# The v, out1 and rank products moved in front of the scores in each head pair's step

## The chip, the cores and the metric

The kernel runs on one core of one Trainium2 chip. The core has five engines that run side by side and wait for each other through semaphores: TensorE (PE, with its weight loads as PEld), VectorE (DVE), ScalarE (ACT), GpSimd (POOL) and SyncE (SP). The metric is the device time of one execution in microseconds (us); lower is better. Products are written into PSUM (eight banks of 128 x 512 floats); all else lies in SBUF.

## The reference, cut to what matters

Eight sequences of 256 tokens and width 256 go through one cross-attention block and one routed feed-forward block:

```
x = x + attn(layernorm(x), ctx)
    xn = layernorm(layernorm(x)) * gamma + beta
    q, k, v = xn @ w_q, ctx @ w_kv         # 16 heads of 64
    out = softmax(q k^T / 8) v, per head; out @ w_out + b_out; times tanh(gate)
x = x + ffn(layernorm(x))                  # argmax of 4 logits chooses one expert per token
    relu(x @ We1[e] + be1[e]) @ We2[e] + be2[e]
```

All of it is float32. The kernel reaches that precision in most products by splitting each operand into a high and a low part and adding three products of the parts (`three`).

## The kernel before, in words

The span has a start (loading and splitting weights), an attention stage of eight batches (one sequence each) and an expert stage. Only the attention stage is touched. A batch has eight steps, `hp` 0 to 7, one for each pair of heads; the pair's running number is `u = 8 * batch + hp`. The attention stage is software-pipelined by hand: in the step of pair `u` PE does, in this order,

1. in some steps the transposes of a whole input: `transposes` of the next context (`pc`, step 0), of the next normalised input `xn` (`px`, step 3), of the feed-forward input `xf` (`tf`, step 5), or the `router` product (`lg`, step 6);
2. `transpose_p` of pair `u - 1`: eight transposes of the normalised softmax values (called "the transposes of p" below, line 1198);
3. `scores` of pair `u + 1`: twelve pairs of matmuls that use half of the array's rows each (line 1186);
4. in steps 2 to 7 one more product, called X below: `out1` (the second half of the output projection of the batch before, step 2), `v1a` and `v1b` (steps 3, 4), `v0a` and `v0b` (steps 5, 6: the values of the next heads), `rank` (step 7: places of tokens in the experts' lists);
5. `attend` of pair `u - 1`: eight matmuls that use half of the array's columns (line 1210), then in step 1 `out0`;
6. `project_qk` of pair `u + 4`: twelve matmuls (lines 1148 to 1150).

All of 1's products and all of 4's share one PSUM bank, `m_ps`. Each of them is a "job" with a running number: it waits until VectorE (or what follows it) has emptied the bank of the job before, counted by `m_free`, and announces itself by `m_done`.

The other engines follow orders of their own, also written by hand. VectorE in a step: `x_affine` (step 3), `x_low` (step 4), `xf_evacuate` (step 5) or `logits` (step 6); `out_low` of pair `u - 2`; the two `maxima` of the scores of pair `u + 1` (line 846); `qk_low`; the first `inverse_sums` (line 853); `v_evacuate` (line 827) or `ranks`; the second `inverse_sums`; `residual` (line 835, steps 1 and 2: it empties the bank of `out0` or `out1`); then in step 2 `norm_c` (line 776, which makes `xn`) and `ffn_norm_a` (lines 767 and 771), in step 3 `ffn_norm_b`, in step 6 `choose` (lines 892 to 898, which makes `hot`), in step 7 `places`. ScalarE in a step: `out_high`, the two evacuations of the transposes of p, `qk_high`, four `exponentials` (line 635), of which each of the two `inverse_sums` needs two. GpSimd multiplies the softmax values by the inverse sums (`normalise`, line 494) behind each `inverse_sums`.

The chain that one set of scores starts is therefore: `scores`, `maxima`, `exponentials`, `inverse_sums`, `normalise`, and one whole step later the transposes of p. In VectorE's queue everything that stands behind the second `inverse_sums` of a step comes after that step's scores.

Of the kernel before, what the change touches and what calls it, by code (L numbers as in the profile page):

```python
# [21 lines left out]
HP = H // 2  # L22
# [5 lines left out]
QS = 4  # L28
# [10 lines left out]
def attention_and_routed_ffn(nc, x, ctx, gamma, beta, w_q, w_kv, w_out, b_out, gate,  # L39
# [3 lines left out]
    with es:  # L43
# [181 lines left out]
        def wait(eng, s, value):  # L225

            if not (isinstance(value, int) and value <= 0):
                eng.wait_ge(s, value)
# [11 lines left out]
        def job(b, name):  # L240

            if isinstance(b, int):
                lists = [BEFORE, FIRST] + [JOBS] * (B - 2) + [LAST, AFTER]
                return sum(len(l) for l in lists[:b + 1]) + lists[b + 1].index(name)
            return len(BEFORE) + len(FIRST) + len(JOBS) * (b - 1) + JOBS.index(name)
# [9 lines left out]
        def wv_ap(w, dc, half):  # L255
            c = (CV + 2 * dc + half) * CH
            return w[:, c:c + CH]
# [28 lines left out]
        def q_of(w, slot, j, t):  # L286
            c = 2 * slot * S + t * P
            return w[half(j), c:c + P]

        def k_of(w, slot, j):  # L290
            c = (2 * slot + 1) * S
            return w[half(j), c:c + S]
# [21 lines left out]
        def is_first(b):  # L314
            return isinstance(b, int) and b == 0

        def is_last(b):
            return isinstance(b, int) and b == B - 1
# [822 lines left out]
        def _(pe):  # L1141
            mm = nc.tensor.matmul

            def three(outp, terms, first=True, final=True):

                n = len(terms)
                for k, (lh, ll, rh, rl) in enumerate(terms):
                    mm(outp, lh, rh, start=first and k == 0, stop=False)  # L1148
                    mm(outp, lh, rl, start=False, stop=False)  # L1149
                    last = mm(outp, ll, rh, start=False, stop=final and k == n - 1)  # L1150
                return last
# [11 lines left out]
            def project_v(jb, hf, kt, par):  # L1163
                wait(pe, m_free, jb)
                s = [slice((par * DC + c) * S + kt * P, (par * DC + c) * S + (kt + 1) * P) for c in range(DC)]
                three(m_ps[:, :], [(ct_hi[:, s[c]], ct_lo[:, s[c]], wv_ap(w_hi, c, hf), wv_ap(w_lo, c, hf))
                                       for c in range(DC)]).then_inc(m_done, 1)

            def transposes(jb, src):

                wait(pe, m_free, jb)
                for t in range(TB):
                    for c in range(DC):
                        last = nc.tensor.transpose(m_ps[:, c * S + t * P:c * S + (t + 1) * P],  # L1174
                                                   src[:, t * D + c * P:t * D + (c + 1) * P], ident[:, :])
                last.then_inc(m_done, 1)

            def scores(u, slot):

                pe.wait_ge(qk_lo, u + 1)  # L1180
                wait(pe, exp_done, 2 * u)
                parts = ((qk_hi_sb, qk_hi_sb), (qk_hi_sb, qk_lo_sb), (qk_lo_sb, qk_hi_sb))
                for t in range(TB):
                    for n, (qw, kw) in enumerate(parts):
                        for j in range(2):
                            last = mm(s_ps[j][:, t * S:(t + 1) * S], q_of(qw, slot, j, t), k_of(kw, slot, j),  # L1186
                                      start=(n == 0), stop=(n == 2))
                            if t == TB - 1 and n == 2:
                                last.then_inc(s_done, 1)

            def transpose_p(u, par, j):
                pe.wait_ge(norm_done, 2 * u + j + 1)
                wait(pe, pt_done, 2 * (u - 1) + j + 1)
                slot = 2 * par + j
                for t in range(TB):
                    for kt in range(TB):
                        c = (slot * TB + t) * S + kt * P
                        last = nc.tensor.transpose(t_ps[j][:, kt * S + t * P:kt * S + (t + 1) * P],  # L1198
                                                   p_sb[:, c:c + P], ident[:, :])
                last.then_inc(t_done, 1)  # L1200
# [22 lines left out]
            def project_out(jb, t, p):  # L1223
                wait(pe, m_free, jb)
                project_out_pairs(m_ps, t, p, 0, HP).then_inc(m_done, 1)

            def router(jb):

                wait(pe, m_free, jb)
                for t in range(TB):  # L1230
                    for c in range(DC):
                        last = mm(m_ps[:, t * E:(t + 1) * E], xt_f[:, c * S + t * P:c * S + (t + 1) * P],  # L1232
                                  wr_c[:, c * E:(c + 1) * E], start=(c == 0), stop=(c == DC - 1))
                last.then_inc(m_done, 1)

            def rank(b, jb):

                wait(pe, m_free, jb)
                pe.wait_ge(hot_done, b + 1)
                mm(m_ps[:, 0:TB * E], upper[:, :], hot[:, :], start=True, stop=True)  # L1240
                mm(m_ps[:, TB * E:2 * TB * E], ones_pp[:, :], hot[:, :], start=True, stop=True).then_inc(m_done, 1)
# [20 lines left out]
            def body(b, p, b_half):  # L1262
                first, last = is_first(b), is_last(b)

                def next_context():

                    pe.wait_ge(c_sem, 16 * (b + 2))
                    transposes(job(b, "pc"), c_in[:, :])

                for hp in range(HP):  # L1270
                    u = 8 * b + hp
                    if hp == 3 and not last:
                        pe.wait_ge(xn_done, b + 2)
                        transposes(job(b, "px"), xn[:, :])
                    if hp == 0 and not (first or last):
                        next_context()
                    if not first:
                        if hp == 5:
                            pe.wait_ge(xf_done, b)
                            transposes(job(b, "tf"), xf[:, :])  # L1280
                        if hp == 6:
                            router(job(b, "lg"))
                    if not (first and hp == 0):
                        transpose_p(u - 1, (hp + 1) % 2, 0)
                        transpose_p(u - 1, (hp + 1) % 2, 1)
                    if not (last and hp == HP - 1):
                        scores(u + 1, (hp + 1) % QS)
                    if hp == 0 and first:
                        next_context()
                    if hp == 2 and not first:  # L1290
                        project_out(job(b, "out1"), 1, 1 - p)
                    if hp == 7 and not first:
                        rank(b - 1, job(b, "rk"))
                    if hp in (3, 4):
                        project_v(job(b, f"v1{'ab'[hp - 3]}"), 1, hp - 3, p)
                    if hp in (5, 6) and not last:
                        project_v(job(b, f"v0{'ab'[hp - 5]}"), 0, hp - 5, 1 - p)
                    if hp == 1:
                        pe.wait_ge(m_free, job(b - 1, "v0b") + 1)
                    if hp == 5:  # L1300
                        pe.wait_ge(m_free, job(b, "v1b") + 1)
                    if not (first and hp == 0):
                        attend(u - 1, (hp - 1) % HP)
                    if hp == 1 and not first:
                        pe.wait_ge(ol_done, u - 1)
                        pe.wait_ge(vo_lo_done, WCH - CV)
                        project_out(job(b, "out0"), 0, 1 - p)
                    if not last or hp + AHEAD < HP:
                        nxt = hp + AHEAD >= HP
                        if hp + AHEAD == HP:  # L1310
                            pe.wait_ge(xt_done, b + 2)
                            pe.wait_ge(m_free, job(b, "pc") + 1)
                        project_qk(u + AHEAD, (hp + AHEAD) % HP, (1 - p) if nxt else p)

            batches(body, pe)

            for j in range(2):
# [113 lines left out]
```

## Time and profile before

| | |
|---|---|
| time, median of 3 runs | 602.13 us (601.97 to 604.46) |
| the profiled execution | 605.1 us, of it span 603.4 us |
| PE busy | 546.0 us (90%) |
| DVE, ACT, POOL busy | 389.9 (65%), 305.7 (51%), 250.4 us (42%) |
| mean granted TensorE clock | 0.959 |
| attention stage | about 27 to 434 us of the span |

The span is the time from the first to the last instruction. The chain that ended last is 86% PE by the page. Of a merged row of the timeline, "x8" says that eight instructions stand in it, and the second number is the time from the first one's start to the last one's end; matmuls overlap, so the distance between the starts of two groups tells what the first one costs.

### The profile page before, as it was taken

Reading aid. Unit: us, or ns where it says so; the run is one execution under the profiler, and the core shown is the slowest. Engines: PE = TensorE matmul, PEld = TensorE weight load, DVE = VectorE, ACT = ScalarE, POOL = GpSimd, SP = SyncE. Lnnn points to the kernel's source line nnn. Section 1 sums busy time; section 2 is a strip of 40 time slices with the busy share of each in tenths; the row PEclk is TensorE's granted clock in tenths of the full one; section 3 lists DMA queues with packets and bytes.
Section 4 is the critical chain, followed back from the end, with each engine's and each line's share of the span. In section 5 each row is a group of like instructions: output and inputs, shape, how many; then the busy total and the mean of one; then the engine's idle time right before and its main releaser. Section 6 shows DMA issues by size and latency. Waiting matters only on the chain.

```text
span 603.4 us, 13331 instructions
## 1 busy us (share of the span) xinstructions
PE 546.0 (90%) x4202; PEld 456.8 (76%) x4203; DVE 389.9 (65%) x933; ACT 305.7 (51%) x891; POOL 250.4 (42%) x302
## 2 busy tenths in 40 slices
PE   1979999999999999999999999997721999999995
PEld 0867787888778778877877887885621898889995
DVE  5666577578577767856766776566388755555452
ACT  3756675575665666657566656657740111121111
POOL 2573444354345336344443633536465122232222
PEclk9979999999999999999999999999855899999999
DMA  8502510010010001001000000125621011111100
GB/s 288 182 11 71 168 62 1 1 38 2 1 37 2 1 0 37 1 1 38 1 1 1 19 1 1 46 106 196 228 68 27 18 37 44 35 37 35 44 18 16
DMA packets 19744, 28.95 MB, mean 48 GB/s; under 512 B 2287, under 2 KB 15984, under 8 KB 19568
## 3 DMA queue, kind: packets, MB, share of 16 engines
q1 hardware_dynamic: 12672, 14.09, 7.3%
q10 hardware_dynamic: 5344, 9.96, 4.7%
q0 software_dynamic: 1680, 4.22, 2.0%
q8 instruction: 35, 0.57, 0.4%
q14 instruction: 13, 0.11, 0.1%
HBM read 22.06 MB, written 6.60 MB: 47 GB/s over the span
## 4 chain that ended last, share of the span: by engine, by line
PE 86%; DVE 7%; ACT 2%; issue 2%; POOL 1%; DMA 1%; POOLq 0%; SPq 0%; DVEq 0%; ACTq 0%
PE bank L1148 19%; PE bank L1149 16%; PE bank L1150 16%; PE bank L1210 10%; PE bank L1186 9%; PE bank L1198 9%; PE bank L1365 3%; PE bank L1174 2%; DVE g_ex L1049 2%; PE bank L1232 1%; ACT p_sb L635 1%; DMA w_lo<-in_w_q 1%; POOL w_lo L511 1%; PE bank L1345 1%; DVE neg_max L846 1%
## 5 line engine op out<-in xcount | busy, mean ns | idle before, releaser
L494 POOL TENSOR_TENSOR p_sb<-p_sb,inv_sum 128x512 f32<-128x512 f32 x128 | 131.0, 1044 | 169.9 <-DVE inv_sum L853 169.6
L635 ACT ACTIVATE p_sb<-bank,neg_max 128x256 f32<-128x256 f32 x256 | 117.9, 473 | 30.4 <-DVE neg_max L846 30.2
L643 ACT ACTIVATE pt_sb<-bank 128x512 f32<-128x512 f32 x128 | 69.7, 597 | 105.0 <-PE bank L1198 104.3
L846 DVE TENSOR_REDUCE neg_max<-bank 128x2 f32<-128x512 f32 x128 | 82.4, 686 | 56.7 <-PE bank L1186 56.7
L1210 PE MATMUL bank<-pt_sb,v_sb 128*64 128x256 f32 x512 | 71.2, 400 | 4.3 <-DVE o_lo L859 3.6
L739 ACT ACTIVATE h1t_hi<-bank 128x512 fp32r<-128x512 f32 x38 | 20.7, 596 | 103.0 <-PE bank L1365 103.0
L1198 PE MATMUL bank<-ident,p_sb 128*128 128x128 f32 x512 | 67.7, 276 | 0.0
L1198 PEld LDWEIGHTS bank<-ident,p_sb 128*128 128x128 f32 x512 | 58.8, 143 | 1.1 <-issue 1.1
L598 POOL DMA_INDIRECT out_x<-y_sb,idx x19 | 19.1, 1004 | 85.9 <-DVE y_sb L1107 85.9
L1210 PEld LDWEIGHTS bank<-pt_sb,v_sb 128*64 128x64 f32 x512 | 31.9, 138 | 28.6 <-issue 15.0
L635 ACT ACTIVATION_READ_ACCUMULATOR p_sb<-bank,neg_max 128x1 f32 x256 | 51.9, 203 | 0.0
L840 DVE TENSOR_TENSOR qk_lo_sb<-bank,qk_hi_sb 128x512 fp32r<-128x512 f32 x64 | 43.5, 679 | 2.1 <-ACT qk_hi_sb L628 2.1
L1148 PE MATMUL bank<-xt_hi,w_hi 128*128 128x256 f32 x128 | 42.5, 332 | 1.7 <-DVE ct_lo L821 1.5
L1148 PE MATMUL bank<-w_hi,h1t_hi 128*128 x152 | 42.2, 277 | 1.1 <-DVE h1t_lo L1091 1.1
L1186 PE MATMUL bank<-qk_hi_sb 64*128 64x256 f32 x256 | 42.6, 329 | 0.3 <-ACT p_sb L635 0.3
L1149 PE MATMUL bank<-w_lo,h1t_hi 128*128 x152 | 42.0, 276 | 0.0
L1150 PE MATMUL bank<-w_hi,h1t_lo 128*128 x152 | 42.0, 276 | 0.0
L1148 PEld LDWEIGHTS bank<-xt_hi,w_hi 128*128 128x128 f32 x128 | 24.7, 193 | 22.6 <-issue 21.5
L628 ACT ACTIVATE qk_hi_sb<-bank 128x512 fp32r<-128x512 f32 x64 | 38.7, 605 | 1.9 <-PE bank L1150 1.9
L1148 PE MATMUL bank<-wo_hi,o_hi 128*128 128x256 f32 x128 | 38.5, 301 | 0.0
L1150 PE MATMUL bank<-ct_hi,w_lo 128*128 128x256 f32 x128 | 36.7, 287 | 0.0
L1149 PE MATMUL bank<-ct_lo,w_hi 128*128 128x256 f32 x128 | 36.7, 287 | 0.0
(148 smaller groups left out, 1443.6 us busy)
## 6 DMA issues: line engine op xcount, KB each, us to landing
w_lo<-in_we ACTq DMA_DIRECT2D x4, 1024.0 KB, 4.8
w_lo<-in_we ACTq DMA_DIRECT2D x1, 4096.0 KB, 13.5
xg<-expert_rows SPq DMA_DIRECT2D x19, 129.5 KB, 2.0
c_in<-in_ctx SPq DMA_DIRECT2D x8, 256.0 KB
expert_rows<-xn SPq DMA_DIRECT2D x5, 388.5 KB, 3.2
x_all<-in_x SPq DMA_DIRECT2D x1, 1792.0 KB, 10.7
x_all<-in_be ACTq DMA_DIRECT2D x1, 1536.0 KB, 6.2
w_lo<-in_w_q SPq DMA_DIRECT2D x2, 512.0 KB, 6.5
```

What stands on the lines that cost most here:

```text
L494: g.tensor_tensor(pv, pv, rs, ALU.mult).then_inc(norm_done, 1)
L628: a.activation(qk_pair(qk_hi_sb, slot), qk_ps[slot % 2][:, :], ACT.Copy).then_inc(qk_hi, 1)
L635: last = a.activation(p_sb[:, (slot * TB + t) * S:(slot * TB + t + 1) * S], s_ps[j][:, t * S:(t + 1) * S], ACT.Exp, bias=neg_max[:, slot * ...
L643: a.activation(pt_sb[:, j * TB * S:(j + 1) * TB * S], t_ps[j][:, :], ACT.Copy).then_inc(pt_done, 1)
L840: v.tensor_tensor(qk_pair(qk_lo_sb, slot), qk_ps[slot % 2][:, :], qk_pair(qk_hi_sb, slot).bitcast(F32), ALU.subtract).then_inc(qk_lo, 1)
L846: v.tensor_reduce(neg_max[:, slot * TB:(slot + 1) * TB], s_ps[j][:, :].rearrange("p (t k) -> p t k", t=TB), AX.X, ALU.max, negate=True).th ...
L1148: mm(outp, lh, rh, start=first and k == 0, stop=False)
L1149: mm(outp, lh, rl, start=False, stop=False)
L1150: last = mm(outp, ll, rh, start=False, stop=final and k == n - 1)
L1186: last = mm(s_ps[j][:, t * S:(t + 1) * S], q_of(qw, slot, j, t), k_of(kw, slot, j), start=(n == 0), stop=(n == 2))
L1198: last = nc.tensor.transpose(t_ps[j][:, kt * S + t * P:kt * S + (t + 1) * P], p_sb[:, c:c + P], ident[:, :])
L1210: last = mm(o_ps[half(j), 0:S], v_sb[:, c:c + DH], pt_sb[:, (j * TB + kt) * S:(j * TB + kt + 1) * S], start=(kt == 0), stop=(kt == TB - 1))
```

## The change

PE's program alone is reordered. In each step the scores of pair `u + 1` are issued behind X (and in the very first step behind the first `next_context`), directly in front of `attend`. No instruction is added or removed on any engine, and the orders of VectorE, ScalarE, GpSimd and SyncE stay as they are.

```diff
@@ -1283,8 +1283,6 @@
                     if not (first and hp == 0):
                         transpose_p(u - 1, (hp + 1) % 2, 0)
                         transpose_p(u - 1, (hp + 1) % 2, 1)
-                    if not (last and hp == HP - 1):
-                        scores(u + 1, (hp + 1) % QS)
                     if hp == 0 and first:
                         next_context()
                     if hp == 2 and not first:
@@ -1295,6 +1293,8 @@
                         project_v(job(b, f"v1{'ab'[hp - 3]}"), 1, hp - 3, p)
                     if hp in (5, 6) and not last:
                         project_v(job(b, f"v0{'ab'[hp - 5]}"), 0, hp - 5, 1 - p)
+                    if not (last and hp == HP - 1):
+                        scores(u + 1, (hp + 1) % QS)
                     if hp == 1:
                         pe.wait_ge(m_free, job(b - 1, "v0b") + 1)
                     if hp == 5:
```

On PE, around the end of step 2 and the start of step 3 of a batch in the loop, before; `wo_hi` marks `out1`, `qk_hi_sb` the scores, `pt_sb,v_sb` attend, `ident,xn` the transposes px:

```order
L1186 MATMUL bank<-qk_hi_sb,qk_lo_sb 128x256 x2
L228 REGISTER_ALU
L1148 MATMUL bank<-wo_hi,o_hi 128x256 [waits m_free]
...
L1150 MATMUL bank<-wo_hi,o_lo 128x256
L1210 MATMUL bank<-pt_sb,v_sb 64x256 [waits ol_done,pt_done]
...
L1148 MATMUL bank<-xt_hi,w_hi 128x256 [waits qk_lo]
...
L228 REGISTER_ALU [waits xn_done]
L1174 MATMUL bank<-ident,xn 128x128 [waits m_free]
```

The same place now:

```order
L1150 MATMUL bank<-wo_hi,o_lo 128x256
L228 REGISTER_ALU [waits qk_lo]
L1186 MATMUL bank<-qk_hi_sb 128x256 [waits exp_done]
...
L1210 MATMUL bank<-pt_sb,v_sb 64x256 [waits ol_done,pt_done]
...
L1148 MATMUL bank<-xt_hi,w_hi 128x256 [waits qk_lo]
...
L228 REGISTER_ALU [waits xn_done]
L1174 MATMUL bank<-ident,xn 128x128 [waits m_free]
```

The 24 matmuls of `out1` stood between the scores and attend; now they stand ahead of the scores, and only attend and the query/key product stand between the scores and the wait for `xn_done`.

On PE, step 3 from px to attend, before; `w_hi,ct_hi` marks `v1a`, `ident,p_sb` the transposes of p:

```order
L1174 MATMUL bank<-ident,xn 128x128 [waits m_free]
...
L1198 MATMUL bank<-ident,p_sb 128x128 [waits pt_done,norm_done]
...
L228 REGISTER_ALU [waits qk_lo]
L1186 MATMUL bank<-qk_hi_sb 128x256 [waits exp_done]
...
L1148 MATMUL bank<-w_hi,ct_hi 128x512 [waits m_free]
...
L1210 MATMUL bank<-pt_sb,v_sb 64x256 [waits ol_done,pt_done]
```

The same place now:

```order
L1174 MATMUL bank<-ident,xn 128x128 [waits m_free]
...
L1198 MATMUL bank<-ident,p_sb 128x128 [waits pt_done,norm_done]
...
L1148 MATMUL bank<-w_hi,ct_hi 128x512 [waits m_free]
...
L228 REGISTER_ALU [waits qk_lo]
L1186 MATMUL bank<-qk_hi_sb 128x256 [waits exp_done]
...
L1210 MATMUL bank<-pt_sb,v_sb 64x256 [waits ol_done,pt_done]
```

`v1a`, which waits for the bank of px, now follows the transposes of p with no scores in between.

On PE, step 7, before; `hot,upper` and `hot,ones_pp` are the rank product:

```order
L1198 MATMUL bank<-ident,p_sb 128x128 [waits pt_done,norm_done]
...
L1186 MATMUL bank<-qk_hi_sb 128x256 [waits exp_done]
...
L1240 MATMUL bank<-hot,upper 128x8 [waits hot_done,m_free]
L1241 MATMUL bank<-hot,ones_pp 128x8
L1210 MATMUL bank<-pt_sb,v_sb 64x256 [waits ol_done,pt_done]
```

The same place now:

```order
L1198 MATMUL bank<-ident,p_sb 128x128 [waits pt_done,norm_done]
...
L1240 MATMUL bank<-hot,upper 128x8 [waits hot_done,m_free]
L1241 MATMUL bank<-hot,ones_pp 128x8
L228 REGISTER_ALU [waits qk_lo]
L1186 MATMUL bank<-qk_hi_sb 128x256 [waits exp_done]
...
L1210 MATMUL bank<-pt_sb,v_sb 64x256 [waits ol_done,pt_done]
```

The wait for `hot_done` now stands in front of the scores of the step.

## Rows read from the trace of the kernel before

**Rows 1.** Windows of one batch: stretch, length, each engine's busy us, PE clock, DMA.

```profile
75.00:122.00 47.00, 47.00 (x390) 38.45 (x390) 32.31 (x82) 29.38 (x90) 18.57 (x22) 1.00 0.06 23
```

**Rows 2.** Timeline of PE, steps 2 and 3: start, us, engine, line, tiles, count.

```profile
238.66 1.04 PE L1198 MATMUL bank<-ident,p_sb 128*128 128x128 f32 x8
239.62 0.39 PE L1186 MATMUL bank<-qk_hi_sb 64*128 64x256 f32 x2
...
240.53 0.39 PE L1148 MATMUL bank<-wo_hi,o_hi 128*128 128x256 f32 x1
...
243.59 1.08 PE L1210 MATMUL bank<-pt_sb,v_sb 128*64 128x256 f32 x8
244.61 0.39 PE L1148 MATMUL bank<-xt_hi,w_hi 128*128 128x256 f32 x1
...
246.14 0.60 PE L1174 MATMUL bank<-ident,xn 128*128 128x128 f32 x4
246.57 1.04 PE L1198 MATMUL bank<-ident,p_sb 128*128 128x128 f32 x8
```

**Rows 3.** Timeline of DVE in the same two steps.

```profile
243.32 0.17 DVE L853 RECIPROCAL inv_sum<-row_sum 128x2 f32<-128x2 f32 x1 [0.73 <-ACT p_sb L635]
243.82 0.48 DVE L835 SCALAR_TENSOR_TENSOR stage<-bank,tanh_c,x_all 128x256 f32<-128x256 f32 x1 [0.33 <-PE bank L1150]
244.22 0.96 DVE L776 TENSOR_SCALAR xn<-xn,mv,rstd 128x256 f32<-128x256 f32 x2
...
246.00 0.25 DVE L771 BATCH_NORM_AGGREGATE mv<-bst 128x2 f32<-128x6 f32 x2 [0.15 <-DVE bst L767]
246.78 0.99 DVE L809 TENSOR_SCALAR xt_f<-bank,gamma_c,beta_c 128x256 f32<-128x256 f32 x2 [0.53 <-PE bank L1174]
```

**Rows 4.** Timeline of POOL and DVE, a norm beside a normalise, and step 2's normalise.

```profile
236.73 2.03 POOL L494 TENSOR_TENSOR p_sb<-p_sb,inv_sum 128x512 f32<-128x512 f32 x2
237.95 1.29 DVE L776 TENSOR_SCALAR xn<-x_all,mv,rstd 128x256 f32 x2
242.67 2.04 POOL L494 TENSOR_TENSOR p_sb<-p_sb,inv_sum 128x512 f32<-128x512 f32 x2 [1.20 <-DVE inv_sum L853]
```

**Rows 5.** Timeline of PE and DVE, scores and what follows them in steps 5 and 6.

```profile
260.00 0.39 PE L1186 MATMUL bank<-qk_hi_sb 64*128 64x256 f32 x2
262.89 0.69 DVE L827 COPY v_sb<-bank 128x512 f32<-128x512 f32 x1
266.86 0.38 PE L1186 MATMUL bank<-qk_hi_sb 64*128 64x256 f32 x2
272.19 0.17 DVE L898 TENSOR_TENSOR hot<-e_w,top 128x8 f32<-128x8 f32 x1
```

**Rows 6.** Timeline of PE and DVE, from a rank product to the next batch's first attend.

```profile
121.00 0.39 PE L1240 MATMUL bank<-hot,upper 128*128 128x8 f32 x2
121.55 1.08 PE L1210 MATMUL bank<-pt_sb,v_sb 128*64 128x256 f32 x8
125.50 0.39 PE L1186 MATMUL bank<-qk_hi_sb 64*128 64x256 f32 x2
125.82 0.43 DVE L859 TENSOR_TENSOR o_lo<-bank,o_hi 128x256 fp32r<-128x256 f32 x1
126.40 1.08 PE L1210 MATMUL bank<-pt_sb,v_sb 128*64 128x256 f32 x8
```

**Rows 7.** Timeline of PE at three waits, and a window behind the first.

```profile
39.60 1.98 PE L1210 MATMUL bank<-pt_sb,v_sb 128*64 128x256 f32 x8 [3.17 <-DVE o_lo L859]
45.08 1.22 PE L1198 MATMUL bank<-ident,p_sb 128*128 128x128 f32 x8
278.02 0.65 PE L1174 MATMUL bank<-ident,c_in 128*128 128x128 f32 x4 [1.00 <-issue]
420.90 0.56 PE L1240 MATMUL bank<-hot,upper 128*128 128x8 f32 x2 [2.70 <-DVE hot L898]
42.00:44.00 2.00, 2.00 (x11) 2.00 (x11) 1.58 (x3) 0.29 (x2) 2.00 (x3) 0.50 0.00 0
```

## The prediction

> **What bounds the kernel now.** I read the windows first: in the second batch of the loop PE is busy in all 47.00 of 47.00 us at a granted clock of 1.00, while DVE is busy for 32.31, ACT for 29.38 and POOL for 18.57 [rows 1]. The reader is to see that PE waits for nobody in a batch: whatever makes it wait is added to the span, and an order that only makes another engine faster gives nothing. The timeline came next, PE and DVE side by side [rows 2, 3], to see how near to lateness each thing is that PE asks for. The answer is: near. DVE's work behind a set of scores takes about as long as PE takes to come back and ask for it, and the product X between the scores and attend is what gives it time. The change takes X out of that gap.
>
> I count from s, the start of a step's scores. Behind them attend starts 0.90 us later (125.50 to 126.40) [rows 6], the query/key product 1.02 after attend, and the next step 1.53 after that (243.59, 244.61, 246.14) [rows 2]. Without X in between PE therefore stands at the next step's first instruction at s + 3.45. With X ahead of it DVE's clock still starts at s. The work of PE is the same, so the cost is the sum of the new waits. One figure is used throughout, the time from the end of a DVE instruction to the start of the matmul that it releases: 125.82 + 0.43 = 126.25 to 126.40, 0.15 us [rows 6].
>
> **Wait A, step 2 to 3: px waits for xn.** Step 2 before: s = 239.62; the second inverse sum starts at 243.32, held up by ScalarE's exponentials, so s + 3.70, and this has nothing to do with X. `residual` behind it waited 0.33 us for `out1` [rows 3]; now `out1` is done long before and it starts right behind the inverse sum, at s + 3.78 by the 0.08 between neighbours in DVE's queue (an estimate from the overlap of such rows). `norm_c` follows 0.40 later (243.82 to 244.22), s + 4.18. There it stands beside GpSimd's normalise, which runs until 242.67 + 2.04 = 244.71, s + 5.09 [rows 4]. In the rows a norm of the same size that started inside such a normalise (237.95, 1.29 us) ended at 239.24, 0.48 behind the normalise (236.73 + 2.03 = 238.76). So xn is ready at s + 5.57, and px starts at s + 5.72 where PE wants it at s + 3.45: **2.27 us**. If the norm takes its 0.96 of before, it is ready at s + 5.14 and the wait is 1.84; that is the lower bound. I take 2.27, as the row beside a normalise is the nearer one.
>
> **Wait B, step 3: v1a waits for the bank of px.** The scores gave `x_affine` its time; now only the transposes of p stand between. Behind xn DVE needs until 246.25 for the moments, 1.07 after `norm_c` ended (245.18), then 0.99 for `x_affine` [rows 3]: s + 5.57 + 1.07 + 0.99 + 0.15 = s + 7.78. PE wants v1a at s + 5.72 + 0.43 + 0.96 = s + 7.11 (246.14 to 246.57, 238.66 to 239.62) [rows 2]. **0.67 us**; at least 0, when px itself is later.
>
> **Wait C, step 6 to 7: rank waits for hot.** With s = 266.86, `hot` ends at 272.19 + 0.17 = 272.36 [rows 5]: s + 5.50, released s + 5.65. PE wants rank behind the transposes of p, at s + 3.45 + 0.96 = 4.41. **1.24 us**. Scores used to stand there.
>
> **Waits D, steps 4 to 5 and 5 to 6: tf and the router wait for the bank of v1b and v0a.** With s = 260.00 the evacuation ends at 262.89 + 0.69 = 263.58, s + 3.58, released 3.73 against 3.45 [rows 5]: 0.28 each, **0.56 us**.
>
> These four fall in batches 1 to 6: (2.27 + 0.67 + 1.24 + 0.56) x 6 = 4.74 x 6 = 28.4 us. What is queued behind each wait on PE is the whole rest of the step; nobody else is late through it, since DVE, ACT and POOL then wait for PE.
>
> **Smaller terms.** From batch to batch attend of step 0 already starts exactly when `out_low` lets it (126.25 to 126.40 [rows 6]), counted from the scores of step 7. `rank` moves ahead of those scores, and its 0.55 us (121.00 to 121.55) is not won back there: 0.55 at the four of six crossings without a loop branch, 2.2 us. In the last batch step 4 has no query/key product, so tf stands at s + 0.90 + 1.02 = 1.92 against 3.73: 1.8 us that v1b used to cover. In the first step of all, the context transposes wait for an evacuation that the scores used to cover; they can cost the scores' length, 0.9. Together 4.9. The other moved products, v1b, v0b and out1, ask for a bank that was emptied in time: v0b's 0.28 is inside the wait of D in front of it, and out1's bank has a whole query/key product and the transposes to be emptied in. They cost nothing, and if that cover went they would cost tenths each.
>
> **One gain.** Eight transposes of p take 0.96 until the scores start, but px's four take 0.43 until the next transposes start, which makes 0.86 for eight [rows 2]. So 0.10 us is lost where the array's shape changes. X behind the transposes of p is of the same full shape, so one such loss goes for each of 45 moved blocks (7 out1, 16 v1, 14 v0, 7 rank, 1 context). Twelve of them (v1a and rank in six batches) wait anyway: 33 x 0.10 = 3.3 us less. Not shown: this pair of neighbours itself; the bounds are 0 and 4.5 us.
> The Trainium skill, "TensorEngine Tiling (Array Packing)", section Key Properties, says that changing the tiling mode (not just the tile) drains TensorE. By that rule this change ought to help, since X no longer stands between two kinds of tiles; the rows put a price on the drain, and it is too small to carry the sum.
>
> Sum of the waits: 28.4 + 4.9 - 3.3 = 30.0 us.
>
> **The clock.** The granted clock fell to 0.50 behind the waits of 3.17 and 2.70 us, and not behind one of 1.00 [rows 7]. Once it fell, attend, query/key product and px took from 39.60 to 45.08, 5.48 us, where they take 243.59 to 246.57, 2.98, at full clock [rows 2, 7]: 2.50 us a fall. Wait A with 2.27 lies nearer to 2.70 than to 1.00, and B follows closely; C with 1.24 lies near 1.00. So I count falls at A alone, and because it is shorter than both waits that did it, at four of the six: 10.0 us. The ends, 0 and 6 falls, are kept: 0 to 15.
>
> Against the profiled execution: 605.1 + 30.0 + 10.0 = 645.1 us. That execution was 3.0 above the median of 602.13, so the forecast for the median is **642 us**.
>
> **Rivals.**
> - *The clock holds.* All waits as above, no fall: 602.1 + 30.0 = 632. For it: no row shows a fall behind a wait under 2.70. Against it: PE has little work between A and B.
> - *Half the waits.* Only the two large ones come, A at its lower bound: (1.84 + 1.24) x 6 = 18.5, less 3.3, so 617. For it: D and B are tenths, and DVE may run ahead after a wait. Against it: DVE's chain starts at the scores, so a wait elsewhere gives it nothing.
> - *Clock falls at C as well*: twelve falls, 602.1 + 30.0 + 30.0 = 662. Against it: the 1.00 us wait.
> - *Faster.* The shape changes are all that counts: 45 x 0.10 = 4.5, so 598. Its place is the passage from the transposes of p to X, and it decides as soon as the waits stay under 4.5 / 6 = 0.75 us a batch, so if xn and hot were both ready within some 0.4 us of PE's asking. Against it: the exponentials' 0.73 us hold-up in front of the inverse sum [rows 3] shows DVE's chain bound by ScalarE, not by its own load.
>
> **How the numbers follow.** Forecast 0.54, clock holds 0.22, half the waits 0.11, falls at C 0.04, faster 0.05, and 0.04 for losses and gains that cancel to within 0.5% (3 us, about what a measurement of this kernel can tell from no change). The forecast with its bounds (0 to 6 falls, A from 1.84 to 2.27, the gain from 0 to 4.5) reaches from about 628 to 650; with half the waits below and a wait or two more above, the range is 614 to 655. Faster by over 0.5%: 0.05; within: 0.04; slower: 0.91.
>
> **What would show it.** In the changed trace: a wait of about 2.3 us on px for xn in six batches, with `residual` no longer waiting for PE; 0.5 to 0.7 on v1a for `x_affine`; 1.2 on rank for hot; 0.3 on tf and the router. The chain of waits then shows DVE and ACT inside the batches. A clock of 0.50 behind px in some batches and 1.00 in the others would settle the clock term. It is wrong if PE stays busy throughout a batch, if the waits come at other places, or if one takes over a microsecond more or less than said.

## The result: 4.8% slower

The changed kernel takes 632.71 us (median of 4 runs, 630.7 to 634.13) where the kernel before took 603.3 us beside it on the same chip (4 runs, 601.97 to 605.15): ratio 1.0483, 95% interval 1.0438 to 1.0528. The profiled execution took 632.86 us, its span is 631.1 us, against 605.1 and 603.4 before: 27.8 us more. The forecast was 642 us, so the direction and the range held, and the size was 9 us too high. The time is that of the rival "the clock holds" (632), but this is chance: the clock did fall, it cost about a quarter of what the forecast gave it, and the other terms were not all of that rival's size either.

The page of the changed kernel, the busy times and the chain of work that ended last:

```profile
PE 549.5 (87%) x4202; PEld 459.7 (73%) x4203; DVE 391.1 (62%) x933; ACT 302.6 (48%) x891; POOL 250.5 (40%) x302
...
PE 74%; DVE 13%; ACT 6%; issue 4%; POOL 1%; DMA 1%; POOLq 0%; SPq 0%; DVEq 0%; ACTq 0%
```

The instructions are the same and so is nearly all of their busy time. What changed is the chain: PE had 86% of it and has 74%; DVE and ACT have 19% instead of 9%. PE, which waited for nobody in the windows of [rows 1], now waits inside the batches. The waits of PE by what it waited for (total us, times, longest) say where:

```profile
PE bank L1174 <- DVE xn L776: 22.9, 8, 10.2
...
PE bank L1240 <- DVE hot L898: 11.0, 8, 2.7
...
PE bank L1210 <- DVE o_lo L859: 4.5, 4, 3.1
PE bank L1174 <- DVE v_sb L827: 2.6, 2, 1.7
...
PE bank L1148 <- DVE xt_f L809: 1.3, 4, 0.4
```

Before, the wait for `xn` stood there once (10.3 us, at the start of the span, ahead of the attention stage) and the one for `hot` twice (4.0 us). The seven new ones for `xn` are six of 2.07 to 2.08 us and one of 0.24; the six new ones for `hot` are 1.14 to 1.17 us each, as in this row:

```profile
236.20 0.36 PE L1240 MATMUL bank<-hot,upper 128*128 128x8 f32 x2 [1.14 <-DVE hot L898]
```

Step 2 into step 3 of a batch, PE's timeline (start, us, engine, line, tiles, count; in brackets the idle time before it and who ended it), which answers to [rows 2]:

```profile
257.57 1.08 PE L1210 MATMUL bank<-pt_sb,v_sb 128*64 128x256 f32 x8
258.59 0.39 PE L1148 MATMUL bank<-xt_hi,w_hi 128*128 128x256 f32 x1
...
262.36 0.65 PE L1174 MATMUL bank<-ident,xn 128*128 128x128 f32 x4 [2.08 <-DVE xn L776]
262.85 1.04 PE L1198 MATMUL bank<-ident,p_sb 128*128 128x128 f32 x8
264.23 0.50 PE L1148 MATMUL bank<-w_hi,ct_hi 128*128 128x512 f32 x1 [0.35 <-DVE xt_f L809]
```

and DVE's in the same stretch, which answers to [rows 3]; the scores of this step start at 256.67:

```profile
257.68 1.29 DVE L846 TENSOR_REDUCE neg_max<-bank 128x2 f32<-128x512 f32 x2 [2.76 <-PE bank L1186]
...
260.37 0.17 DVE L853 RECIPROCAL inv_sum<-row_sum 128x2 f32<-128x2 f32 x1 [0.73 <-ACT p_sb L635]
260.58 0.48 DVE L835 SCALAR_TENSOR_TENSOR stage<-bank,tanh_c,x_all 128x256 f32<-128x256 f32 x1
260.99 1.24 DVE L776 TENSOR_SCALAR xn<-xn,mv,rstd 128x256 f32<-128x256 f32 x2
...
263.20 0.97 DVE L809 TENSOR_SCALAR xt_f<-bank,gamma_c,beta_c 128x256 f32<-128x256 f32 x2
```

The reader is to see three things. DVE stands idle for 2.76 us until the scores come, and for the last 0.94 of them `out1` is already done (its last matmul ends at 256.74): what px needs (the residual at 260.58 and the norm at 260.99) could start there, but stands behind the maxima and the inverse sums in DVE's program. The residual no longer waits for PE, as it did for 0.33 us in [rows 3]. And px starts 5.69 us behind the start of the scores, where PE was ready at 3.45. Read backwards, the chain of waits in this stretch is the same story:

```profile
257.69 0.69 DVE neg_max L846
...
258.78 1.57 ACT p_sb L635 x7
...
260.37 0.06 DVE inv_sum L853
...
260.58 0.07 DVE stage L835
...
260.99 0.18 DVE xn L776
```

The whole bill by step, from the starts of PE's groups in one batch of the loop without a fall of the clock (before from 195.78 to 246.14, after from 207.67 to 262.36; the last two columns are experiments below, from 194.77 and 193.04). A step begins where PE starts on px (3), on v1b's transposes of p (4), on tf (5), on the router (6), and so on:

| step | X moved | before | after | all of DVE's first | mended order |
|---|---|---|---|---|---|
| 3 | v1a | 6.45 | 6.91 | 6.73 | 6.45 |
| 4 | v1b | 6.02 | 6.00 | 5.82 | 5.81 |
| 5 | v0a | 6.44 | 6.67 | 6.42 | 6.42 |
| 6 | v0b | 6.86 | 6.77 | 6.66 | 6.66 |
| 7 | rank | 4.95 | 6.14 | 4.76 | 4.77 |
| 0 | none | 4.86 | 5.38 | 4.86 | 4.85 |
| 1 | none | 7.30 | 7.30 | 7.30 | 7.30 |
| 2 | out1 | 7.48 | 9.52 | 7.28 | 7.28 |
| batch | | 50.36 | 54.69 | 49.83 | 49.54 |

Steps 2 and 7 carry the loss. Steps 4 and 6 come out a little shorter: a moved product also gains something, and there the gain outweighs what the step waits.

### The profile page after: what moved, and what is told of

Same layout as the page of the kernel before. It is cut to its first block, busy times and chain, and to the rows that moved or that the text cites. A ratio compares the mean times of both kernels' runs of the same rounds, so it can differ in the third digit from the quotient of the medians.

```text
span 631.1 us, 13331 instructions
## 1 busy us (share of the span) xinstructions
PE 549.5 (87%) x4202; PEld 459.7 (73%) x4203; DVE 391.1 (62%) x933; ACT 302.6 (48%) x891; POOL 250.5 (40%) x302
## 4 chain that ended last, share of the span: by engine, by line
PE 74%; DVE 13%; ACT 6%; issue 4%; POOL 1%; DMA 1%; POOLq 0%; SPq 0%; DVEq 0%; ACTq 0%
PE bank L1148 16%; PE bank L1149 14%; PE bank L1150 14%; PE bank L1186 8%; PE bank L1210 7%; PE bank L1198 7%; ACT p_sb L635 5%; PE bank L1365 3%; DVE neg_max L846 2%; PE bank L1174 2%; DVE g_ex L1049 2%; PE bank L1232 1%; DVE xn L776 1%; DVE score L896 1%; DMA w_lo<-in_w_q 1%
## 5 line engine op out<-in xcount | busy, mean ns | idle before, releaser
L1198 PE MATMUL bank<-ident,p_sb 128*128 128x128 f32 x512 | 69.5, 281 | 0.0
L1149 PE MATMUL bank<-xt_lo,w_hi 128*128 128x256 f32 x128 | 36.9, 288 | 0.0
L1150 PE MATMUL bank<-xt_hi,w_lo 128*128 128x256 f32 x128 | 36.8, 288 | 0.0
## 6 DMA issues: line engine op xcount, KB each, us to landing
x_all<-in_x SPq DMA_DIRECT2D x1, 1792.0 KB, 10.8
```

## The experiments

Ten kernels ran: eight of them timed against the kernel before on the same chip (604.01 us beside the first four, 604.8 beside the next four), the last two executed once each (601.74 beside them). The theory is that of the prediction: DVE's chain starts at the scores, so each product that comes early meets a DVE result that is still behind the scores' work. The main rival is that the order on PE is itself dear.

### One part of the change at a time

Scores behind the product in step 2 alone (`out1`), in all other steps where they were:

```diff
+                    if hp not in (2,) and not (last and hp == HP - 1):
+                        scores(u + 1, (hp + 1) % QS)
                     if hp == 0 and first:
...
-                    if not (last and hp == HP - 1):
+                    if hp in (2,) and not (last and hp == HP - 1):
                         scores(u + 1, (hp + 1) % QS)
```

> The scores go behind out1 in step 2 alone; in all other steps they stay in front as before. Theory of DVE's queue: only the wait of px for xn comes, 2.24 us a batch less the 0.2 us of array-shape change, so step 2 grows by 2.04 us as in the changed kernel; the wait of v1a does not come, since the scores stand in front of it again. 6 x 2.04 = 12.2 us, and about 1 us for each clock fall behind that wait (three in the changed kernel's profile): 12 to 16 us over the kernel before, so 615 to 619. Rival, the moves act together (late scores pile up over the steps on ScalarE): one move alone costs under 5 us. Rival, the order of matmuls itself costs PE time: PE's busy time grows and no wait does.

Measured: 619.05 us (617.09 to 622.26), ratio 1.0255 (1.0194 to 1.0316), 15.0 us more. Its waits of PE for `xn`:

```profile
PE bank L1174 <- DVE xn L776: 23.4, 7, 11.0
```

Six of them are 2.07 or 2.08 us, as in the full change. Half of the loss is this one product. The time is at the top of what was expected. In the profiled execution the clock fell behind four of the six waits, and a fall cost more than the 1 us taken for it: step 3 takes 6.50 us without one and 7.98 to 8.09 with one.

The products of v alone (of this edit and the next two the second half is shown; the first names the other steps, as above):

```diff
-                    if not (last and hp == HP - 1):
+                    if hp in (3, 4, 5, 6) and not (last and hp == HP - 1):
```

> The scores go behind v1a, v1b, v0a and v0b in steps 3 to 6 alone. Theory of DVE's queue: px is asked for when xn is long ready; v1a waits for x_affine only about 0.3 us longer than the scores would have taken, step 4 gains 0.02, step 5 loses 0.23, step 6 gains 0.09: 0.45 x 6 = 2.7 us, and the last batch loses 1.7 us on tf. Together about 4 us, 606 to 609. Rival, the moves act together: under 1 us or over 8.

Measured: 608.06 us (606.83 to 609.98), ratio 1.0079 (1.0056 to 1.0101), 4.1 us more. px no longer waits; v1a still waits for `x_affine`, but for less:

```profile
PE bank L1148 <- DVE xt_f L809: 1.5, 7, 0.2
```

And rank, which stands behind its scores here, now waits for `hot` in six batches, 0.24 to 0.26 us each: v0b in front of the scores of step 6 makes `hot` late.

The rank product alone:

```diff
-                    if not (last and hp == HP - 1):
+                    if hp in (7,) and not (last and hp == HP - 1):
```

> The scores go behind rank in step 7 alone. Theory of DVE's queue: rank waits for hot, step 7 grows by about 1.2 us less what v0b, which now stands behind the scores of step 6 again, gives back. In the kernel before PE reaches the end of the transposes of p in step 7 at the scores of step 6 + 6.0 us, and hot is ready at 5.65: so rank alone does not wait at all, and the cost is only attend of the next batch's first step at three or four crossings (0.5 us each): +1 to +2 us, within 0.5% of before, about 604 to 606. Simple rival that each moved product carries its own wait: 1.2 x 6 + 0.5 x 3 = 8.7 us, 612.

Measured: 603.5 us (602.01 to 607.22), ratio 1.0007 (0.998 to 1.0033): nothing, where 1 to 2 us were expected. Attend of step 0 does wait for `o_lo` as expected (0.45 us at three passages from batch to batch, 0.97 instead of 0.44 at the last), but step 7 is 0.19 us shorter in six batches. The rank row has no wait in front of it:

```profile
222.16 0.29 PE L1240 MATMUL bank<-hot,upper 128*128 128x8 f32 x2
```

So the three parts add up to 15.0 + 4.1 - 0.5 = 18.6 us, and together they cost 29.4. Wait C, which the forecast put on the rank product, isn't there when rank alone is moved. What is missing is an effect of two parts together.

### Which two parts make wait C

`hot` comes out of `choose` in step 6, behind that step's scores. If v0b moves in front of those scores, `choose` is late; if rank moves too, it asks early. So the scores were moved in steps 6 and 7 only:

```diff
-                    if not (last and hp == HP - 1):
+                    if hp in (6, 7) and not (last and hp == HP - 1):
```

> The kernel before with the scores moved behind the product in steps 6 and 7 alone (v0b and rank). Moving rank alone cost nothing (603.5 us against 604.0). Theory (C needs the scores of step 6 late, which make choose late, and rank early): about 1.2 us in each of 6 batches, less two shape changes of 0.17 us: 604 + 7.2 - 2.0 = 609 us, with a wait for hot of about 1.1 us in the rows. Rival (no coupling; the two parts add as they did apart): 604 us.

Measured: 611.95 us (611.02 to 613.77), ratio 1.0142 (1.0095 to 1.0188). The coupling is shown: the two together cost 7.2 us, where rank alone cost nothing. That is most of the 10.8 us that were missing; the rest was not taken apart. The size is 3 us over what was expected. PE's timeline shows the wait, and the windows (granted clock third from the right) that behind this one of the six the clock fell:

```profile
172.21 0.36 PE L1240 MATMUL bank<-hot,upper 128*128 128x8 f32 x2 [1.17 <-DVE hot L898]
...
173.63 1.78 PE L1210 MATMUL bank<-pt_sb,v_sb 128*64 128x256 f32 x8
```

```profile
172.00:174.00 2.00, 1.79 (x20) 1.58 (x22) 0.66 (x3) 0.21 (x1) 0.00 (x0) 0.97 0.00 0
174.00:176.00 2.00, 2.00 (x11) 1.06 (x8) 1.79 (x5) 1.54 (x7) 0.23 (x1) 0.50 0.03 8
```

attend took 1.78 there instead of 1.08. The rest of the 3 us is step 0 and step 7: at three of the six passages from batch to batch attend waited 0.45 or 0.46 us for `o_lo`, and at the last 0.98 where the kernel before waited 0.44, which the expectation had left out; and the gain that it counted at rank does not come while rank waits.

### VectorE's order, with TensorE's order as changed

If DVE's program order is the cause, reordering DVE has to remove each wait and leave PE's new order alone. First the residual and the norm of step 2 ahead of the maxima:

```diff
+                    if hp == 3 and not first:
+                        ffn_norm_a(b - 1, 1 - p, job(b, "out1"))
...
+                    if hp == 2 and not first:
+                        residual(b - 1, 1 - p, b_half if p else b_half - 1, 1, job(b, "out1"))
+                        if not last:
+                            norm_c(b + 1)
                     if not (last and hp == HP - 1):
                         maxima(u + 1, (hp + 1) % 2, 0)
```

> PE as in the changed kernel; in step 2 DVE does residual and norm_c before the maxima of the step (it waits for the scores there anyway), and the moments behind them come after x_affine in step 3. Theory of DVE's queue: xn is ready before px asks, the wait of 2.24 us and the clock falls behind it go; v1a still waits about 0.6 us for x_affine. 6 x 2.24 = 13.4 and about 3 us of clock: 16 us off the changed kernel, about 616. Theory that the wait is ScalarE's lateness or PE's order: no change, 632.

Measured: 616.37 us (614.0 to 618.87), ratio 1.021 (1.0153 to 1.0266): 16 of the 29 us are gone, as expected. DVE's timeline in step 2, where the scores start at 248.50:

```profile
248.73 0.48 DVE L835 SCALAR_TENSOR_TENSOR stage<-bank,tanh_c,x_all 128x256 f32<-128x256 f32 x1 [1.99 <-PE bank L1154]
249.13 0.73 DVE L776 TENSOR_SCALAR xn<-xn,mv,rstd 128x256 f32<-128x256 f32 x2
249.78 1.28 DVE L846 TENSOR_REDUCE neg_max<-bank 128x2 f32<-128x512 f32 x2
```

The residual and the norm now run while PE computes the scores, in time in which DVE was idle. The maxima start 1.28 us behind the start of the scores instead of 1.01, which PE does not feel in this step: px starts with no wait at 251.95.

Then, alone, the choice of the expert ahead of the maxima of step 6:

```diff
+                    if hp == 6 and not first:
+                        choose(job(b, "lg"))
                     if not (last and hp == HP - 1):
                         maxima(u + 1, (hp + 1) % 2, 0)
...
-                        if hp == 6:
-                            choose(job(b, "lg"))
```

> TensorE's order is that of the changed kernel; VectorE does the choice of the expert (which makes hot) ahead of the maxima of step 6 instead of behind the residual's work. Theory (wait C is the rank product reaching hot too early, because VectorE waits for the scores first): the six waits of 1.14 to 1.17 us for hot go, step 7 falls by about 1.2 us in each of 6 batches (7.1 us), and the clock's fall behind the one of them at 402 us (1.5 us) goes too: 632.7 - 8.7 = 624 us. Rival (the maxima, now later, pass the delay on to the transposes of p, or the next product waits instead): 630 to 633 us.

Measured: 628.44 us (626.67 to 630.38), ratio 1.0416 (1.0368 to 1.0463). The median fell by 4.3 us where 8.7 were expected, so this one missed in size. The mechanism held: the six waits are gone (rank at 232.42 has none), the transposes of p and rank in step 7 take 0.87 + 0.44 instead of 2.18 + 0.51, and the batch fell from 54.69 to 53.30. From the first px wait to the last one, the profile gives 270.53 us against 278.15, 7.6 less. Over the whole profiled execution step 7 gives back 9.3 us, and 3.1 are lost again elsewhere: 1.1 up to the end of the first batch, where the clock was low for longer (a mean of 0.57 from 40 to 48 us, 0.79 in the changed kernel); 1.0 at the last passage between batches, where attend now waits 0.97 us for `o_lo`; and 1.0 at the end of the last batch, where attend waits 3.19 us for the transposed p. That is 6.2 us less by the spans. This execution, 626.67 us, is the fastest of the four, with a mean clock of 0.956; the other three had 0.946 or 0.947. That more falls of the clock make up what the median lacks beyond this is argued from these clocks and not shown row by row.

Then all that the next product needs: residual and norm as above, the choice, the evacuations of v1 and v0 and the ranks ahead of the maxima, the places ahead of the inverse sums:

```diff
+                    if hp == 6 and not first:
+                        choose(job(b, "lg"))
+                    if hp in (3, 4):
+                        v_evacuate(job(b, f"v1{'ab'[hp - 3]}"), 1, hp - 3)
+                    if hp in (5, 6) and not last:
+                        v_evacuate(job(b, f"v0{'ab'[hp - 5]}"), 0, hp - 5)
+                    if hp == 7 and not first:
+                        ranks(job(b, "rk"))
                     if not (last and hp == HP - 1):
                         maxima(u + 1, (hp + 1) % 2, 0)
```

> TensorE's order of the changed kernel throughout; VectorE does what the next product needs (residual and norm of step 2, the choice in step 6, the evacuations of v1 and v0 in steps 3 to 6, the ranks in step 7) ahead of the maxima of the step. Theory (every loss of the change is a wait for a VectorE result that stands behind the maxima; the order on TensorE itself gains 0.17 us at each of some 45 moved products): 603.3 - 7.7 + 0.9 (first step's context transposes) + 1.3 (x_affine, 0.22 each) + 1.5 (step 0) = 599 us. Rival (VectorE's maxima come so much later that the transposes of p wait instead, some 0.5 us in 45 steps): 620 us or more.

Measured: 600.65 us (599.5 to 602.16), ratio 0.9942 (0.9919 to 0.9964). px and rank, the two products with the large waits, start without one:

```profile
194.77 0.60 PE L1178 MATMUL bank<-ident,xn 128*128 128x128 f32 x4
...
221.27 0.29 PE L1244 MATMUL bank<-hot,upper 128*128 128x8 f32 x2
```

The same order of TensorE that costs 4.8% is 0.6% faster than before once VectorE's program serves it. The rival is out: the order on PE is not dear.

Last, the same, but in step 3 and in the first context the scores stand where they were, since v1a waits for `x_affine` there in any case (0.22 us, in every batch but the last of the run above), and v1a's evacuation as before:

```diff
+                    if hp not in (2, 4, 5, 6, 7) and not (last and hp == HP - 1):
+                        scores(u + 1, (hp + 1) % QS)
...
-                    if not (last and hp == HP - 1):
+                    if hp in (2, 4, 5, 6, 7) and not (last and hp == HP - 1):
                         scores(u + 1, (hp + 1) % QS)
```

> As the run with all of VectorE's work first, but the scores stand behind the product only in steps 2, 4, 5, 6 and 7; in step 3 (v1a, which waits for x_affine) and in the first context they stand as before. Theory: 33 moved products at 0.17 us gain 5.6 us and nothing waits: 603.3 - 5.6 = 597 to 598 us. Rival (the gain at a moved product is not the order's but comes from the delays behind it): 603 us.

Measured: 597.45 us (596.43 to 598.55), ratio 0.9891 (0.9856 to 0.9925): better than both kernels, 1.1% under the one before. Its chain:

```profile
PE 87%; DVE 7%; ACT 2%; issue 1%; DMA 1%; POOL 0%; POOLq 0%; SPq 0%; DVEq 0%; ACTq 0%
```

PE has the chain back, and no new wait is in the batches but the last. Steps 2, 4, 6 and 7 are shorter, as the table above has it: batches 1 to 6 give 4.8 of the 7.4 us between the two profiled spans, and the rest lies in the first and the last batch and behind them. In these steps PE had no wait to lose before [rows 1], so it is TensorE's order that shortens them; VectorE's new order with TensorE's old one was not run.

### Where the gain at a moved product comes from

Behind the transposes of p a product starts 0.79 us after them, the scores (twelve matmuls, in six pairs) 0.97. That could be the change of the array's shape, as the prediction had it, or something about scores that stand right behind those transposes. Two edits of step 4 of the mended order tell them apart. In the first, X goes in front of the transposes: two changes of shape remain, but the scores follow the transposes again.

```diff
+                    if hp == 4:
+                        project_v(job(b, "v1b"), 1, 1, p)
                     if not (first and hp == 0):
                         transpose_p(u - 1, (hp + 1) % 2, 0)
...
-                    if hp in (3, 4):
-                        project_v(job(b, f"v1{'ab'[hp - 3]}"), 1, hp - 3, p)
+                    if hp == 3:
+                        project_v(job(b, "v1a"), 1, 0, p)
```

> The mended order (the run in which scores stand behind the product in steps 2, 4, 5, 6 and 7), with one edit: in step 4 v1b goes in front of the transposes of p, so that the order is X, transposes, scores, attend. Step 4 was 6.02 us before and 5.81 with transposes, X, scores, attend. Theory (the saving is one change of the array's shape less, from four stretches in three changes of shape to two): X and the transposes are both full, so two changes remain and step 4 stays at 5.8 us. Rival (the saving comes from what follows the transposes of p: scores right behind them are dear): step 4 goes back to 6.0 us.

In the second, three of X's six matmuls stand in front of the scores and three behind: the transposes are followed by a full product, but there are three changes of shape.

```diff
+                    if hp == 4:
+                        project_v_term(job(b, "v1b"), 1, 1, p, 0)
                     if hp in (2, 4, 5, 6, 7) and not (last and hp == HP - 1):
                         scores(u + 1, (hp + 1) % QS)
+                    if hp == 4:
+                        for c in range(1, DC):
+                            project_v_term(job(b, "v1b"), 1, 1, p, c)
```

> The mended order again, with one edit: in step 4 v1b is cut in two, three products in front of the scores and three behind, so that the order is transposes, half of X, scores, half of X, attend. Theory (a change of shape costs): X stands between scores and attend again, so there are three changes and step 4 goes back to about 6.0 us. Rival (what follows the transposes of p decides): the transposes are followed by a full product, so step 4 stays at 5.8 us.

Step 4 with X in front, on PE's timeline (X, transposes of p, scores, attend, and tf, which begins step 5):

```profile
200.01 0.40 PE L1154 MATMUL bank<-w_hi,ct_hi 128*128 128x512 f32 x1
...
201.41 1.03 PE L1204 MATMUL bank<-ident,p_sb 128*128 128x128 f32 x8
202.37 0.39 PE L1192 MATMUL bank<-qk_hi_sb 64*128 64x256 f32 x2
...
203.28 1.08 PE L1216 MATMUL bank<-pt_sb,v_sb 128*64 128x256 f32 x8
...
205.83 0.60 PE L1180 MATMUL bank<-ident,xf 128*128 128x128 f32 x4
```

and with X cut in two:

```profile
200.26 1.03 PE L1213 MATMUL bank<-ident,p_sb 128*128 128x128 f32 x8
201.05 0.48 PE L1154 MATMUL bank<-w_hi,ct_hi 128*128 128x512 f32 x1
...
201.93 0.39 PE L1201 MATMUL bank<-qk_hi_sb 64*128 64x256 f32 x2
...
202.84 0.50 PE L1154 MATMUL bank<-w_hi,ct_hi 128*128 128x512 f32 x1
...
203.73 1.08 PE L1225 MATMUL bank<-pt_sb,v_sb 128*64 128x256 f32 x8
...
206.27 0.60 PE L1189 MATMUL bank<-ident,xf 128*128 128x128 f32 x4
```

With X in front, step 4 takes 205.83 - 200.01 = 5.82 us, though the scores again start 0.96 us behind the transposes. Cut in two it takes 206.27 - 200.26 = 6.01, though X starts 0.79 behind them. Before it was 6.02, in the mended order 5.81. So what follows the transposes of p does not decide. In the two orders of 5.8 us scores and attend are neighbours, and in the two of 6.0 a full product stands between them, which makes one change of shape more: that change is worth 0.20 us here. Whether every change costs the same, these four orders cannot tell. The whole times are 598.1 and 600.74 us; in the second, v1b's end also lies behind the scores, and v0a waits 0.22 us for tf's evacuation in step 5.

## Why the prediction was right and where it was wrong

By its own steps, in the profiled executions, where the forecast was 40.0 us more and 27.8 came (29.4 by the medians):

| term | forecast, us | measured, us |
|---|---|---|
| Wait A, px | 2.27 x 6 = 13.6 | 2.24 and px 0.05 longer: 13.7 |
| Wait B, v1a | 0.67 x 6 = 4.0 | 0.41 x 6 = 2.5 |
| Wait C, rank | 1.24 x 6 = 7.4 | 1.18 x 6 = 7.1 |
| Waits D, tf and router | 0.56 x 6 = 3.4 | 0.51 x 6 = 3.1 |
| batch to batch | 0.55 x 4 = 2.2 | 0.53 x 3 = 1.6 |
| last batch, first step | 1.8 + 0.9 | 1.6 + 1.2 |
| gain, shape | -0.10 x 33 = -3.3 | -0.20 x 23 - 0.02 x 6 - 0.14 = -4.9 |
| clock | 2.50 x 4 = 10.0 | 3.2 + 1.5 - 1.6 - 0.6 = 2.5 |
| not in the forecast | none | -0.5 - 0.3 = -0.8 |
| sum | 40.0 | 27.6 |

- **Wait A** came as worked out: xn was ready 5.56 us behind the scores' start (5.57 forecast), because the norm again ran beside GpSimd's normalise: it took 1.24 us, where it took 0.96 with less of it beside a normalise [rows 3, 4] and takes 0.73 in the run with the norm first, where no normalise runs beside it.
- **Wait B** was mis-sized, 0.41 for 0.67. From px's transposes of p to v1a are 1.38 us instead of 0.97, so 0.41. `x_affine` ended 7.50 us behind the scores, not 7.63, and in the three batches in which the clock fell behind px, the slower transposes covered all of the wait or all but 0.10 us; the table counts it six times, since the price of a fall there is taken against a batch that has it.
- **Wait C** has the forecast's size but is not rank's alone, as the prediction reads: it needs v0b in front of the scores of step 6. The working had it right (it counts from step 6's scores); only the runs show that moving rank by itself is free.
- **Waits D** have the forecast's size, though made up otherwise: from the start of the product in front to tf and to the router it took 0.18 and 0.17 us longer, and tf and the router themselves took 0.06 and 0.10 more until the next start.
- **The gain** was mis-sized too: 0.20 us for one change of shape, where 0.10 was taken from px's and p's transposes. Those rows held other things too; the pair itself could only be seen afterwards. At v0a it does not come: there X starts 0.94 us behind the transposes and not 0.79, since it now meets tf's evacuation (in the mended order that ends at 206.63 and v0a starts at 206.68); in the first batch, which has no tf, it comes in full. So do the gains at out1, v1b and v0b (22 blocks); v1a of the last batch has 0.14, and at the remaining three of the 33 none is seen.
- **The clock** was the step that failed. Windows of the changed trace behind the px at 95.40 and behind the rank of the last full batch:

```profile
96.00:98.00 2.00, 1.90 (x11) 1.40 (x10) 1.47 (x5) 1.39 (x3) 0.89 (x2) 0.63 0.00 0
98.00:100.00 2.00, 2.00 (x6) 1.19 (x4) 0.00 (x0) 0.29 (x1) 0.00 (x0) 0.51 0.00 0
...
402.00:404.00 2.00, 1.91 (x20) 1.69 (x22) 0.66 (x2) 0.10 (x1) 0.00 (x0) 0.93 0.00 0
404.00:406.00 2.00, 2.00 (x11) 1.06 (x8) 1.66 (x5) 1.66 (x7) 0.35 (x1) 0.50 0.00 0
406.00:408.00 2.00, 2.00 (x15) 2.00 (x14) 1.61 (x6) 0.54 (x3) 1.69 (x2) 0.71 0.00 0
```

It fell behind three of the six px waits (four forecast) and behind one of the six rank waits (none forecast). The number was near; the price was not. From px to the scores took 4.68, 4.41 and 4.46 us where a batch without a fall has 3.46, so a fall added 0.95 to 1.22 us; in the run with out1 alone, where v1a has no wait for it to hide, it was 1.48 to 1.59. The one behind rank cost 1.5 (attend and query/key product 1.72 + 2.38 instead of 1.02 + 1.53). The forecast took 2.50 from [rows 7], where the clock was low for about twice as long. Eight microseconds around that wait in the kernel before, and eight around the px at 151.29 of the changed one (the granted clock is the third number from the right):

```profile
38.00:46.00 8.00, 6.40 (x31) 5.36 (x32) 5.15 (x14) 2.31 (x10) 5.47 (x6) 0.57 0.01 3
...
150.00:158.00 8.00, 6.71 (x41) 5.46 (x42) 4.68 (x13) 2.25 (x6) 1.58 (x3) 0.79 0.00 1
```

The wait from which the price was taken is in the changed kernel too (3.15 us, up to 40.77), and there the clock from 40 to 48 us is 0.79 as well: the fall behind it costs 1.6 us and not 2.50, and its step 9.18 instead of 9.74, 0.6 back. So the price was one sample of something that varies behind the same wait. And the fall that was there before, behind the rank wait of 2.70 us at 420.90 [rows 7], became shorter: from that rank to the next one took 23.43 us before and 21.85 now, 1.6 back.

Two terms were in no forecast. A wait of 0.44 us of attend for `o_lo`, at the last passage between batches (381.15 before), is gone behind the fall at rank, 0.5 back in its step; and the two waits at the loop's branch are 0.3 us shorter together (1.05 and 1.10 us, 1.49 and 1.00 before).

The sum of the measured terms is 27.6 against 27.8 us. Of the rivals, "faster" named the right thing to ask, whether xn and hot are ready when PE asks, but put its cause on ScalarE: the exponentials hold up DVE's chain only because the norm stands behind them in DVE's program. Its end, 598, is what the mended order reaches (597.45), with fewer moved products, twice the gain at most of them, and a part that lies outside the six batches of the loop.

The Trainium skill, "TensorEngine Tiling (Array Packing)", section Key Properties, says that a change of the tiling mode drains TensorE. The trace agrees in step 4: X beside products of its own shape saves 0.20 us, in front of the transposes of p or behind them, and cut in two it saves nothing.

What stays open: why the clock falls behind some waits of 2.08 us and not behind others. In the profiled executions of the three kernels with these waits it fell behind 10 of 18 (3, 4 and 3 of six), and behind 2 of 18 waits of 1.14 to 1.17 us; it did not fall behind one of 1.72 (tf of the last batch).

## What to carry to other kernels

When work on the bounding engine changes places, count from what starts the other engine's chain (here the scores), not from the moved product, and ask of each product behind it which result stands behind that chain only by program order. If it is program order, move the consumer's work along with the product: the same order on TensorE was 4.8% slower with VectorE's program as it was and 0.6% faster with it reordered. And move parts one at a time but add them with care, since a wait can need two of them.

## What the runs showed of the hardware

- One change of the array's shape fewer in step 4 is worth 0.20 us on TensorE (6.02 to 5.82), whichever product follows the transposes of p.
- The granted clock fell to its lower level, 1.2 of 2.4 GHz, behind waits as short as 1.14 to 1.17 us in 2 of 18 cases, and a fall cost 1.5 to 1.6 us where no other wait hid part of it; the one in [rows 7] cost 2.50, and behind the same wait in the changed kernel 1.6.
- From the start of a group of transposes or router matmuls behind a wait to the next start it takes 0.06 to 0.10 us longer (px 0.49 for 0.44, the router 0.91 for 0.81), so a wait costs a little more than its idle time.
